# A two-layer feature-crossing kernel: the order of the first slabs' work

### Which function is being tuned?

```python
e = stack([tbl_f[ids[:, f]] for f in range(32)], axis=1)     # 1024 x 32 fields x 32 dims
x0 = prev = e
for W in (filter_0, filter_1):                               # (32*32) x 128, then (32*128) x 128
    z = einsum('bhd,bmd->bhmd', x0, prev)
    cur = relu(einsum('bpd,pn->bnd', z.reshape(b, h*m, d), W[0]))
    prev = cur
    outs.append(cur)
z = sum(concatenate(outs, axis=1), axis=-1)                  # 1024 x 256
h = concatenate([z, dense_ctx], axis=1)
h = maximum(h @ W_top1 + b_top1, 0); h = maximum(h @ W_top2 + b_top2, 0); y = h @ W_top3
```

### What does the change do?

Slab 0's tiles 0 and 1 take turns, step by step (tile 0 group 0, tile 1 group 0, tile 0 group 1, and so on); all counts of products go by an explicit order. Two of these steps are put ahead of the matmuls of the second half's first layer. Tile 1's roles get one more A. The rounding and subtracting of the filter's groups 2 to 7 is hung on steps 1 to 9. Slab 1's field products are made at steps 10 to 18, its transposes at 14 to 22, their copies at 13 to 19, its layer 1 at 24 to 28; slab 2's pair products start at step 30 and end at 42.

```diff
-FIRST_ROLES = ["ADADAADA", "ADADADAD", "ADADADAD", "ADADAADA"]
+FIRST_ROLES = ["ADADAADA", "AADADADA", "ADADADAD", "ADADAADA"]
...
+def taken_in_order():
+    side_by_side = [(tile, k) for k in range(TILE_STEPS) for tile in range(TILES // 2)]
+    return side_by_side + [(tile, k) for tile in range(TILES // 2, ALL_TILES) for k in range(TILE_STEPS)]
+
+ORDER = taken_in_order()
...
-    1: LEAD | {"x0": [27], "multiply": [27, 25, 23, 21, 19], "copy": [24, 22, 20, 18, 16],
-               "transpose": [22, 20, 18, 17, 15], "layer 1": [13, 12, 11, 10, 9], "finish": [7], "low": [6],
+    1: LEAD | {"x0": [22], "multiply": [22, 20, 18, 17, 14], "copy": [19, 18, 17, 15, 13],
+               "transpose": [18, 16, 14, 12, 10], "layer 1": [8, 7, 6, 5, 4], "finish": [5], "low": [3],
                "sum": [-17], "pairs": [], "last high": [], "last low": []},
-    EARLY: LEAD | {"pairs": [42, 39, 36, 33, 29], "last high": [27], "last low": [25],
+    EARLY: LEAD | {"pairs": [34, 31, 28, 25, 22], "last high": [20], "last low": [18],
...
-FIRST_SUM_AT = 9
+FIRST_SUM_AT = 20
...
-W1_HIGH = [0, 2, 4, 6]
-W1_HIGH_AT = {0: 6, 2: 7}
-W1_LOW = [2, 4, 6]
-W1_LOW_AT = {1: [6], 3: [7]}
-W0_LAST_AT = 3
-W0_HIGH_AT, W0_LOW_AT = 8, 17
+EARLY_STEPS = 2
+FIRST_SPLIT_AT = 5
+FIRST_BANK = 4
+W1_HIGH_AT = {1: [2, 3], 2: [4], 3: [5], 4: [6], 7: [7]}
+W1_LOW_AT = {1: [2, 3], 3: [4], 5: [5], 8: [6], 9: [7]}
+W0_LAST_AT = 17
+W0_HIGH_AT, W0_LOW_AT = 22, 25
...
+        def bank_of(step):
+            return mix[(step + FIRST_BANK) % MIX_BANKS]
...
             turn_half(0)
             copy_half(0)
+            low_w1(0)
             turn_half(1)
-            for k in range(W1_LOW[0]):
-                low_w1(k)
+            split_first(0)
             copy_half(1)
-            split_first(0)
-            for k in range(W1_LOW[0], W1_LOW[1]):
-                low_w1(k)
-            split_first(1)
-            for k in range(W1_LOW[1], W1_LOW[2]):
-                low_w1(k)
+            low_w1(1)
...
                 if half == 0:
                     pe.wait_ge(w0_ready, 2)
+                else:
+                    for s in range(EARLY_STEPS):
+                        layer2(0, s)
                 for t in range(CHUNKS):
                     first_layer1(half, t)
             for n in range(SLABS):
-                for s in range(STEPS):
+                for s in range(EARLY_STEPS if n == 0 else 0, STEPS):
```

More of the change, by code:

```diff
@@ L76, in d_steps, with prods_with, macs_with, all_prods @@
     return [k for k, r in enumerate(roles(tile)) if r == "D"]
[L79 to L86, removed]
+def taken_in_order():
+    side_by_side = [(tile, k) for k in range(TILE_STEPS) for tile in range(TILES // 2)]
+    return side_by_side + [(tile, k) for tile in range(TILES // 2, ALL_TILES) for k in range(TILE_STEPS)]
+ORDER = taken_in_order()
+SCALAR_ORDER = [(tile, k) for tile, k in ORDER if roles(tile)[k] == "A"]
+VECTOR_ORDER = [(tile, k) for tile, k in ORDER if roles(tile)[k] == "D"]
+def prods_with(tile, i):
+    return SCALAR_ORDER.index((tile, a_steps(tile)[i])) + 1
+def macs_with(tile, i):
+    return (VECTOR_ORDER.index((tile, d_steps(tile)[i])) + 1) * GROUP
+def all_prods(tile):
+    return prods_with(tile, -1)
+def all_macs(tile):
+    return macs_with(tile, -1)
 def additions(tile):
@@ L243, in bank_taken @@
 def bank_taken(step):
-    tile, k = divmod(step, TILE_STEPS)
+    tile, k = ORDER[step]
     if k in a_steps(tile):
-        return "A", prods_before(tile) + a_steps(tile).index(k) + 1
-    return "D", macs_before(tile) + (d_steps(tile).index(k) + 1) * GROUP
+        return "A", prods_with(tile, a_steps(tile).index(k))
+    return "D", macs_with(tile, d_steps(tile).index(k))
 def build_program(nc, dense_t, ids_t, table, folds_in, tails_in, last_folds_in, w1_in, small_in,
@@ L386, in by_row @@
             return ap.rearrange("p (b j d) -> p b j d", j=TILES, d=TILE_DIM)
+        def bank_of(step):
+            return mix[(step + FIRST_BANK) % MIX_BANKS]
         def mlp_bank(c):
-            return mix[(SLABS * STEPS + c) % MIX_BANKS]
+            return bank_of(SLABS * STEPS + c)
         def half_cols(half):
@@ L519, in add_product @@
                 if i + 2 < products:
-                    pool.wait_ge(prods_done, prods_before(tile) + i + 3)
+                    pool.wait_ge(prods_done, prods_with(tile, i + 2))
                     nc.gpsimd.tensor_tensor(total, mine[1] if i == 0 else total, mine[i + 2],
@@ L523, in add_product @@
                 else:
-                    pool.wait_ge(macs_done, macs_before(tile + 1))
+                    pool.wait_ge(macs_done, all_macs(tile))
                     nc.gpsimd.tensor_tensor(total, total, mine[0], ALU.add).then_inc(sums_done, 1)
@@ L543, in add_slots @@
                 half = HALF_SLOTS * GROUP * UNITS
-                pool.wait_ge(prods_done, prods_before(tile) + 2 * HALF_SLOTS)
-                pool.wait_ge(macs_done, macs_before(tile + 1))
+                pool.wait_ge(prods_done, prods_with(tile, 2 * HALF_SLOTS - 1))
+                pool.wait_ge(macs_done, all_macs(tile))
                 nc.gpsimd.dma_start(slots[:, 0:half], slots[:, half:], accum_op=ALU.add
@@ L556, in add_rest @@
                 for i, more in enumerate(mine[2 * HALF_SLOTS:]):
-                    pool.wait_ge(prods_done, prods_before(tile) + 2 * HALF_SLOTS + i + 1)
+                    pool.wait_ge(prods_done, prods_with(tile, 2 * HALF_SLOTS + i))
                     pool.wait_ge(sums_done, sums_before(tile) + i + 1)
@@ L568, in add_up_last @@
                 pool.wait_ge(folds_done, 2 * (LAST_TILE - 2) + 1)
-                pool.wait_ge(prods_done, prods_before(LAST_TILE) + 3)
+                pool.wait_ge(prods_done, prods_with(LAST_TILE, 2))
                 mine = [prod[:, LAST_TILE % PROD_TILES, a, :] for a in range(1, 3)]
@@ L614, in multiply @@
             def multiply(n, s):
-                j, k = divmod(s, TILE_STEPS)
-                tile = n * TILES + j
+                tile, k = ORDER[n * STEPS + s]
+                j = tile % TILES
                 i = a_steps(tile).index(k)
@@ L628, in multiply @@
                     op = nc.scalar.activation(prod[:, tile % PROD_TILES, i, cols],
-                                              mix[(n * STEPS + s) % MIX_BANKS][:, cols],
+                                              bank_of(n * STEPS + s)[:, cols],
                                               ACT.Copy, scale=scale_of(n, j, h))
@@ L658, in finish_layer1 @@
                 nc.scalar.activation(by_row(cur1[:]), by_tile(layer1_ps[:]), ACT.Relu).then_inc(cur1_ready, 1)
-            rounded = 0
             for half in range(HALVES):
-                for k in range(rounded, W1_HIGH[half]):
-                    round_w1(k)
-                rounded = W1_HIGH[half]
                 if half > 0:
+                    for k in range(EARLY_STEPS):
+                        round_w1(k)
                     finish_first(half - 1)
@@ L669, in _ @@
                         copy_pairs(0, half, t)
[L670 to L674, removed]
             for n in range(SLABS):
                 for s in range(STEPS):
-                    if s % TILE_STEPS in a_steps(n * TILES + s // TILE_STEPS):
+                    tile, k = ORDER[n * STEPS + s]
+                    if k in a_steps(tile):
                         multiply(n, s)
-                    if n * STEPS + s in W1_HIGH_AT:
-                        round_w1(W1_HIGH_AT[s])
+                    for late in W1_HIGH_AT.get(n * STEPS + s, []):
+                        round_w1(late)
+                    if n * STEPS + s == EARLY_STEPS - 1:
+                        finish_first(HALVES - 1)
                     if n * STEPS + s == W0_HIGH_AT:
@@ L799, in multiply_add @@
                 if i == 0:
-                    dve.wait_ge(prods_done, prods_before(tile) + 1)
+                    dve.wait_ge(prods_done, prods_with(tile, 0))
                 dve.wait_ge(mix_done, n * STEPS + s + 1)
@@ L806, in multiply_add @@
                     if i > 0:
-                        dve.wait_ge(macs_done, macs_before(tile) + (i - 1) * GROUP + u + 1)
-                    nc.vector.scalar_tensor_tensor(so_far, mix[(n * STEPS + s) % MIX_BANKS][:, cols],
+                        dve.wait_ge(macs_done, macs_with(tile, i - 1) - GROUP + u + 1)
+                    nc.vector.scalar_tensor_tensor(so_far, bank_of(n * STEPS + s)[:, cols],
                                                    scale_of(n, j, h), so_far,
@@ L872, in _ @@
             copy_half(0)
+            low_w1(0)
             turn_half(1)
-            for k in range(W1_LOW[0]):
-                low_w1(k)
+            split_first(0)
             copy_half(1)
-            split_first(0)
-            for k in range(W1_LOW[0], W1_LOW[1]):
-                low_w1(k)
-            split_first(1)
-            for k in range(W1_LOW[1], W1_LOW[2]):
-                low_w1(k)
+            low_w1(1)
             for n in range(SLABS):
                 for s in range(STEPS):
```

(19 more changed lines are left out.)

### Where does the old version spend its time?

How to read it: one execution, slowest core, us unless ns; L and a number is a source line. 1 busy time by engine, 2 the same in 40 slices (tenths; PEclk the granted TensorE clock), 3 DMA queues, 4 the chain that set the end, 5 groups by cost and what they waited for, 6 DMA issues and landing times.

```text
span 238.7 us, 3885 instructions; the slowest of 8 cores (236.1 to 238.7 us)
## 1 busy us (share of the span) xinstructions
PE 231.4 (97%) x1016; PEld 179.5 (75%) x1016; DVE 185.0 (78%) x593; ACT 176.2 (74%) x611; POOL 164.5 (69%) x176
## 2 busy tenths in 40 slices
PE   7997999999999999999999999999999999999996
PEld 7974776777776777876788778877787778888885
DVE  2777986799499867999596986979696729698971
ACT  2358983896697768995799669986899579988622
POOL 4546578488795987899878775586729672968740
PEclk9999999999999999999999999999999999999999
DMA  3494089489893699558755697454406533455200
GB/s 94 101 209 117 16 175 223 103 164 251 196 233 80 130 258 294 98 111 195 210 93 103 143 224 196 77 99 89 87 13 121 99 67 61 88 97 112 56 3 0
DMA packets 13672, 30.36 MB, mean 127 GB/s; under 512 B 2273, under 2 KB 4354, under 8 KB 13650
## 3 DMA queue, kind: packets, MB, share of 16 engines
q0 software_dynamic: 5344, 16.26, 37.1%
q1 hardware_dynamic: 8306, 13.86, 20.2%
HBM read 13.59 MB, written 0.79 MB: 60 GB/s over the span
## 4 chain that ended last, share of the span: by engine, by line
PE 81%; DVE 7%; DMA 5%; ACT 3%; issue 2%; POOL 1%; SPq 0%; DVEq 0%
PE mix L993 23%; PE mix L995 22%; PE mix L994 22%; PE layer_ps L972 9%; DVE prod L808 4%; DMA prod<-in_w 3%; PE layer_ps L964 2%; ACT prod L628 2%; DVE pairs L757 2%; DMA land<-in_table,idx 1%; POOL land L505 1%; PE layer_ps L946 1%; DMA ids_sb<-in_ids_t 1%; PE mix L1084 1%; PE mix L1037 1%
## 5 line engine op out<-in xcount | busy, mean ns | idle before, releaser
L628 ACT ACTIVATE prod<-mix,x 128x128 f32<-128x128 f32 x420 | 116.4, 387 | 29.6 <-PE mix L995 28.4
L808 DVE SCALAR_TENSOR_TENSOR prod<-mix,x,prod 128x128 f32<-128x128 f32 x348 | 95.1, 341 | 28.4 <-ACT prod L628 19.3
L993 PE MATMUL mix<-w_hi,cur_hi 128*128 128x512 f32 x256 | 113.8, 444 | 2.6 <-DVE w_lo L709 2.1
L995 PE MATMUL mix<-w_hi,cur_lo 128*128 128x512 f32 x256 | 100.2, 391 | 0.0
L994 PE MATMUL mix<-w_lo,cur_hi 128*128 128x512 f32 x256 | 100.2, 391 | 0.0
L993 PEld LDWEIGHTS mix<-w_hi,cur_hi 128*128 128x128 f32 x256 | 48.1, 188 | 21.3 <-issue 5.8
L994 PEld LDWEIGHTS mix<-w_lo,cur_hi 128*128 128x128 f32 x256 | 48.2, 188 | 15.4 <-issue 7.0
L995 PEld LDWEIGHTS mix<-w_hi,cur_lo 128*128 128x128 f32 x256 | 48.0, 188 | 10.5
L546 POOL DMA_DIRECT2D prod<-prod x30 | 28.0, 932 | 33.6 <-DVE prod L808 25.7
L555 POOL TENSOR_TENSOR part<-prod 128x512 f32<-128x512 f32 x30 | 47.6, 1586 | 5.0 <-DMA prod<-prod 5.0
L628 ACT ACTIVATE prod<-mix,x_twice 128x128 f32<-128x128 f32 x144 | 40.1, 397 | 11.0 <-PE mix L995 10.8
(11 more groups left out here) (84 smaller groups left out, 128.8 us busy)
## 6 DMA issues: line engine op xcount, KB each, us to landing
prod<-prod POOLq DMA_DIRECT2D x30, 512.0 KB, 5.1
window<-fields_scratch SPq DMA_DIRECT2D x24, 256.0 KB, 5.8
prod<-in_w SPq DMA_DIRECT2D x4, 512.0 KB, 5.9
base<-fields_scratch SPq DMA_DIRECT2D x6, 256.0 KB, 4.1
top<-in_top SPq DMA_DIRECT2D x2, 512.0 KB, 8.8
fields_scratch<-land SPq DMA_DIRECT2D x12, 64.0 KB
base_last<-fields_scratch SPq DMA_DIRECT2D x9, 64.0 KB, 3.4
window_last<-fields_scratch SPq DMA_DIRECT2D x9, 64.0 KB, 2.4
```

The lines of the kernel that those rows point to most:

```text
L628: op = nc.scalar.activation(prod[:, tile % PROD_TILES, i, cols], mix[(n * STEPS + s) % MIX_BANKS][:, cols], ACT.Copy, scale=scale_of(n, j, h))
L808: nc.vector.scalar_tensor_tensor(so_far, mix[(n * STEPS + s) % MIX_BANKS][:, cols], scale_of(n, j, h), so_far, ALU.mult, ALU.add).then_inc ...
L993: nc.tensor.matmul(bank[:], hi, w1_hi[:, cols], start=True, stop=False)
L995: nc.tensor.matmul(bank[:], lo, w1_hi[:, cols], start=False, stop=True).then_inc(mix_done, 1)
```

### How fast was the old version?

| | |
|---|---|
| median of 3 runs | 240.83 us (240.66 to 242.16) |
| profiled execution, its own time | 240.64 us |
| its span, slowest core (core 1) | 238.7 us; the eight cores 236.1 to 238.7 |
| granted TensorE clock | 1.0 on every core |
| TensorE matmul busy | 231.4 us (97%) |
| VectorE busy | 185.0 us (78%) |
| ScalarE busy | 176.2 us (74%) |
| GpSimd busy | 164.5 us (69%) |
| chain that ended last, by engine | TensorE 81%, VectorE 7%, DMA 5%, ScalarE 3% |

### What was expected?

TensorE was taken as the limit once it has its operands, from about 11 to 49 us. Gain 2.6 less 0.7, less 0.3 for late copies, plus 0.3 for longer waits: 1.9 us, giving 238.9 us, range 237.4 to 240.9.

### Faster or slower?

New time over old: 1.0052, so slower.

| | before | after |
|---|---|---|
| median of the runs taken side by side | 240.96 us | 242.28 us |
| ratio, with its 95% interval | | 1.0052 [1.0032, 1.0072] |
| profiled execution, its own time | 240.64 us | 245.26 us |
| its span, slowest core | 238.7 us (core 1) | 243.1 us (core 3) |
| VectorE instructions | x593 | x589 |

A forecast was written before the change was run, and what follows sets the result against it.

The forecast's parts named there:

- The three waits and the 0.52 us go: 2.6 us gross: TensorE, 11 to 26 us: filter-subtraction waits of 0.51, 0.94, 0.67 us and 0.52 us behind VectorE's copies vanish, gaining about 2.6 us.
- The subtraction ahead of the second half costs 0.7 us: VectorE subtracts filter step 0 (0.68 us) before turning the second half, holding TensorE's transposes by about as much.
- ScalarE's lag stays inside the six banks; slab 1's copies come 0.3 to 0.9 us late: ScalarE, with one more step, stays within six banks; its slab 1 copies reach the transposes late, costing about 0.3 us.
- Layer 1 of slab 1 ends four steps ahead, at 0.69 us a step: enough, barely: Before slab 1's end: four steps give 2.8 us for some 2 us of two roundings and a subtraction.
- The prediction's other side: ScalarE over six banks behind, slab 1's layer 1 late, step 32 waits 3 to 5 us: about 243.5 us; slower by over 1%: 0.09.
- Behind step 32 all is as it was; the products stay ahead of their use: After step 32 TensorE carries the lead to the end; slab 2's products move later but stay ahead of their use.
- The 0.3 us that the prediction added for waits longer than their idle time: Front's single waits are a little longer start to start than their idle time shows, worth 0.3 us more gain.

### Why was the prediction wrong: the front gained little, and the end lost half a microsecond?

The prediction was 238.9 us, 1.9 us faster; measured was 1.25 us slower (ratio 1.0052 [1.0032, 1.0072]). Two of its steps failed: that the waits taken out of the front, which is all that lies ahead of step 32, would be a gain to the end of the chain, and that behind step 32 all would be as it was.

**The main cause.** The largest single part of the loss stands where the change has no line: in the last 12 us. With one step given from VectorE to ScalarE, VectorE's program became nine instructions shorter, and its fetch of 8,192 B fell 1.6 us into the last accumulating transfer instead of 0.55 us ahead of it. The transfer took 3.37 us instead of 2.8, GpSimd's additions came 0.6 us late, VectorE's fold ran beside the last of them at 1.31 us instead of 0.72 (core 2), and the end took 12.11 us instead of 11.56 in the mean of the eight cores. This is shown: with nine spare instructions given back to VectorE, and nothing else touched, the end took 11.55 us and the kernel 1.0007 [0.9978, 1.0036] of the time before. What is left of the change is then neither gain nor loss, and the question is where the predicted 1.9 us went.

On the fetch itself, the Trainium skill ("Runtime: NRT & Kernel Launch", Instruction fetch mechanics) says that an engine fetches its next page of instructions by a DMA queue of its own while it runs the present one, at a cost mostly hidden. The trace agrees for the engine that fetches: VectorE worked without a break from 217.1 to 224.9 us, over the whole transfer, 218.3 to 221.7 (core 2). It was another engine's transfer that paid, with 0.57 us.

**"The three waits and the 0.52 us go: 2.6 us gross."** This step failed. The waits are gone: TensorE was busy all 5 us from 20 to 25. But others came ahead of step 32: on every core 0.19 to 0.67 us before the second half's transposes and 1.12 us or more at step 14, and on three cores 1.19 to 2.18 us at step 22. The idle time of TensorE that the timeline marks up to step 32 is 2.2 us with the new front (mean of 24 cores: the changed kernel, that with the spare instructions and that with slab 2's last subtraction one step earlier, whose fronts are the same) and 2.3 us with the old one (mean of 16 cores, 1.12 to 3.11: the kernel before, and that with only slab 2's later products). So the idle time moved and hardly shrank. From VectorE's first turning of gathered rows to step 32 the old front takes 38.8 us on its best cores, and 40.3 us in the mean of the 16; the new one 38.9 at its best, and 40.1 in the mean of the 24. The 0.2 us between the means are less than their scatter.

**"The subtraction ahead of the second half costs 0.7 us."** Up to 1.4: VectorE first waits 0.72 us for ScalarE's rounding and then subtracts for 0.69 us before it turns the second half. On every core the two halves are now at least 4.1 us apart; before, 2.7 us where the rows landed early. This hits just the cores that had the shortest waits to lose.

**"ScalarE's lag stays inside the six banks; slab 1's copies come 0.3 to 0.9 us late."** The banks held. The wait came from the other engine: VectorE's first field product was late by 1.12 us on every core, and on three cores its last one by 1.19 to 2.18 us, where VectorE's 0.22 us product took 1.28 us, and on one of them the 0.41 us sum ahead of it 1.40, beside GpSimd's additions. VectorE's load from 18 to 31 us, without a break, was not in the sum at all.

**"Layer 1 of slab 1 ends four steps ahead, at 0.69 us a step: enough, barely."** It held with slab 2's products late. The 0.69 us was right, but by luck: 1.63 us is the time between two steps with 0.67 us of idle time between them, and the 0.94 us that were taken off stand ahead of the first of the two. With slab 2's products put back to their old steps TensorE waited 1.7 to 4.9 us at step 32 on seven cores, and the kernel took 1.0185 [1.0125, 1.0244] of the time before, 245.6 us. The prediction's other side had a wait of that size at that step, 3 to 5 us and 243.5 us, but by another mechanism: ScalarE did not fall behind; VectorE stood up to 5.05 us for a window (a transfer that reads slab 2's fields back from memory) that had not landed when the faster front asked for it. The change avoids it by moving the products.

**"Behind step 32 all is as it was; the products stay ahead of their use."** This step failed. The products no longer stayed ahead: layer 1's last term, at step 49, waits 0.70 to 2.07 us on all eight cores behind a subtraction. In the old kernel, the late products alone brought a wait of 1.3 us and made steps 32 to 64 take 27.66 us instead of 27.16. That half microsecond is less than the wait, since TensorE had slack in its banks. A wait of 0.70 us costs nothing: those cores take 27.07 us for the stretch, as against 27.0 on five cores of the old kernel with no wait. Beyond it a wait costs its length: 27.4 us with 1.1 us, 27.66 with 1.3, 28.4 to 28.5 with 2.05. With the subtraction one step earlier the wait was nearly gone and the stretch 0.2 us shorter (27.43 instead of 27.65), as VectorE, still behind, then held banks back.

**Why the front can't be mended wait by wait.** With all four taken away together (end restored, copies, transposes, products and subtraction moved), step 14 came 1.8 us sooner, step 32 did not, and the kernel took 1.0013 [0.9989, 1.0037] of the time before. New waits, 0.32 to 1.68 us behind ScalarE and up to 0.45 us behind VectorE, took their place. On half of the cores ScalarE and VectorE have no break from about 17 to 34 us, so TensorE's lead lasts only until its operands are due; from there to step 32 it waits for nothing, and there is nothing left to take away.

**The sum.** The mean span of all eight cores went up by 0.8 us, from 237.0 to 237.8. The end is 0.55 us of it (shown). The late products are about 0.4 us: alone in the old kernel they raised the mean span from 237.0 to 237.4, and with the subtraction one step earlier the changed kernel's fell from 237.8 to 237.4. The front gives back 0.1 to 0.2. A further 0.2 us lie outside the span, where every kernel with the new front has a mean of 2.20 to 2.22 us and those with the old one 1.98 to 2.00; no run was made on its reason, and it stays open. That makes 1.0 us; the rest of the 1.25 is within the interval. The 0.3 us that the prediction added for waits longer than their idle time shows up in no run as a gain.

**Not the cause: the clock.** Core 3 of the profiled execution, the slowest at 243.1 us, is a tempting answer. After its wait of 2.37 us its granted clock was 0.50, then 0.69, before it was back at 1.0. The windows view of that core, 28 to 36 us (length, busy times, then granted clock, DMA share and GB/s):

```profile
...
28.00:30.00 2.00, 1.26 (x7) 1.10 (x8) 2.00 (x6) 0.63 (x2) 0.37 (x1) 0.95 0.19 46
30.00:32.00 2.00, 2.00 (x8) 1.59 (x7) 2.00 (x7) 1.18 (x5) 1.39 (x2) 0.50 0.59 151
32.00:34.00 2.00, 2.00 (x8) 1.64 (x7) 0.56 (x1) 1.60 (x5) 1.74 (x2) 0.69 1.00 228
34.00:36.00 2.00, 2.00 (x13) 1.65 (x12) 0.00 (x0) 1.35 (x6) 1.74 (x2) 1.00 1.03 232
...
```

TensorE does 8 matmuls in 2 us at half the clock and 13 at the full one. That core pays for it, but single cores with a lowered clock are as common before: 12% of the cores in the runs of the changed kernel, 13% in those of the kernel before.

### What carries over to other kernels?

Before you add up waits, ask what TensorE will meet next once they are gone, and look at all the cores: those that waited least show what the new order costs. Check the load of every engine in the stretch that is packed tighter, not only of the two in the sum; where those that feed TensorE are full, a wait taken away comes back as others. A wait that fits into the slack of the banks costs nothing, and only what lies beyond it counts. When a change that should touch only the start makes a fixed loss at the end, compare the fetches of instructions against the last transfers, and try a few spare instructions.

### What did the runs show of the hardware?

- One instruction fetch of 8,192 B, itself 0.32 us long, in the midst of an accumulating transfer of 144 packets made it 0.57 us longer, on all eight cores and in every kernel whose fetch fell there. Nine instructions more on VectorE moved it out.
- VectorE instructions took three to six times as long beside GpSimd's additions: 0.41 became 1.40 us, 0.22 became 1.28. The Trainium skill ("SBUF — State Buffer", Who interferes with whom) says that a VectorE instruction with two SBUF inputs contends with a GpSimd instruction that reads SBUF, as its second input comes by the read interface that the two share. The trace agrees: the 0.22 us product, held to 1.28, ended within 0.1 us of GpSimd's 1.26 us addition.
- After waits of TensorE of 1.81 to 2.41 us single cores had a granted clock down to 0.50 (1.2 instead of 2.4 GHz) in the 2 to 4 us that followed; other cores with waits of 2.31 and 2.37 us kept 1.0.
